# First query weights loaded right behind x, mixtures computed by gate columns first, dummy products in TensorE's waits, a two-column copy moved to ScalarE

## What was changed

- The first chunk of the query weights (256 KB) is issued behind x and ahead of the constants, and the five constants of the first stage become one tensor of 264 columns; the causal tile is spread over four heads by a broadcast in ScalarE's copy. The uniform tile is filled by a memset and not loaded.
- A mixture's gate and expert columns (138) become a small weight block of their own, split during the cross-attention stage ahead, as are the up weights. The head products of a tile are computed first, the 512 dense columns behind them, in the PSUM bank in which the up products then add. The gate chain runs tile by tile, with the shift by the maximum in the exponential's bias and ties told by a floor of the smallest normal number.
- x1 splits its weights one step earlier, so that the last batch (the dense weights of f1) is split within its loop.
- `spin` issues dummy products of 512 columns into an unused bank at 18 places: 9, 2, 2, 2 and four times 2 in a0, 11 and 3 at the end of x0, 3 and 2 in f0, 6, 2, 2 and 3 in a1, 2 and 2 in x1, 9, 3 and 2 in f1.
- In a1 the copy of two columns of the low part is made by ScalarE instead of VectorE.

```diff
@@ -66,6 +66,13 @@
     pass
 
 
+def spin(k, bank, n):
+
+    for _ in range(n):
+        k.nc.tensor.matmul(bank[:].rearrange("p (a n) -> p a n", n=P), k.uniform[:],
+                           k.uniform[:].unsqueeze(1).to_broadcast([P, KT, P]), start=True, stop=True)
+
+
 class Stream:
...
@@ -124,10 +131,12 @@
 
                     sp.wait_ge(*self.used[before])
             if b == 0:
-                sp.dma_start(self.raw[:, 0, 0:1], src[:, 0:1]).then_inc(self.first, 16)
                 sp.dma_start(self.raw[:, 0, 1:], src[:, 1:]).then_inc(self.arrived[0], 16)
             else:
                 sp.dma_start(self.raw[:, b % self.RAW], src).then_inc(self.arrived[b % self.RAW], 16)
+
+    def load_first(self, sp):
+        sp.dma_start(self.raw[:, 0, 0:1], self.batches[0][1][:, 0:1]).then_inc(self.first, 16)
 
...
@@ -346,16 +356,15 @@
         sp.dma_start(kvraw, a["a0_wkv"]).then_inc(m.kv_in, 16)
         for kts, arrived in zip(halves(), x_in):
             sp.dma_start(xraw[:, kts], a["xT"][:, kts]).then_inc(arrived, 16)
-        for dst, src in ((cols[:, 0:NCH], a["a0_bq"]), (cols[:, NCH:NCH + 1], a["a0_bkv"]),
-                         (cols[:, NCH + 1:], a["stack"]), (k.ident[:], a["identity"]), (caus_f[:], a["causal4"])):
-            sp.dma_start(dst, src).then_inc(m.cst, 16)
+        w.load_first(sp)
+        sp.dma_start(k.first[:], a["first"]).then_inc(m.cst, 16)
 
     def load_late(sp):
         for dst, src in ((bo_b[:], a["a0_bo"].partition_broadcast(P)),
                          (k.acc[:], a["x"].rearrange("(t p) d -> p t d", p=P))):
             sp.dma_start(dst, src).then_inc(m.cst2, 16)
 
-    CST = 16 * 5
+    CST = 16
 
...
@@ -547,6 +556,7 @@
 
     def tensor(pe, context_keys):
 
+        spin(k, XB, 9)
         pe.wait_ge(m.kv_lo, 1)
...
+        spin(k, XB, 2)
         query(0)
+        spin(k, TB[0], 2)
         pe.wait_ge(m.kv_done, 1)
         for t in range(NT):
             last = nc.tensor.transpose(OB[0][:, t * P:(t + 1) * P], kv[:, t * P:(t + 1) * P], k.ident[:])
         last.then_inc(m.vt_ready, 1)
         pe.wait_ge(m.picks, 2)
         stack(0, 0)
+        spin(k, TB[0], 2)
         pe.wait_ge(m.cst_split, 2)
 
         def scores(u):
@@ -628,6 +641,8 @@
         scores(0)
         stack(0, 1)
         for u in range(UB + 6):
+            if u < 4:
+                spin(k, TB[1], 2)
             if u + 1 < UB:
                 scores(u + 1)
...
                 project(pe, u - 1)
+        pe.wait_ge(m.q_sq, NT * X0_GROUPS)
+        spin(k, QB[0], 11)
         probabilities(pe, X0_GROUPS - 1)
+        spin(k, QB[0], 3)
         project(pe, X0_GROUPS - 1)
 
...
+            if u == 2:
+                small.high(act, 0)
+                small.high(act, 1)
         probabilities_high(act, X0_GROUPS - 1)
 
...
+            if u in (2, 3):
+                small.low(pool, u - 2)
 
 
...
+def mixture_parts(stack, k, tag, inputs):
+
+    nc = k.nc
+    (graw, uraw, _, _, _), loaded = inputs
+
+    def sb(name, shape):
+        return stack.enter_context(nc.sbuf_tensor(f"{tag}_{name}", shape, R))
+
+    gh, gl, uh, ul = sb("gh", [P, KT, HEAD]), sb("gl", [P, KT, HEAD]), sb("uh", [P, D]), sb("ul", [P, D])
+    splits = ((graw, gh, gl), (uraw, uh, ul))
+    m = semaphores(k, tag + "p", "w_hi w_lo")
+
+    def high(act, i):
+        raw, rounded, _ = splits[i]
+        act.wait_ge(loaded, 64)
+        nc.scalar.activation(rounded[:], raw[:], ACT.Copy).then_inc(m.w_hi, 1)
+
+    def low(pool, i):
+        raw, rounded, rest = splits[i]
+        pool.wait_ge(m.w_hi, i + 1)
+        nc.gpsimd.tensor_tensor(rest[:], raw[:], f32(rounded[:]), ALU.subtract).then_inc(m.w_lo, 1)
+
+    return Parts(gh, gl, uh, ul, high, low, m.w_lo)
+
+
+def mixture(own, k, tag, a, inputs, small, before, norm, rows, tiles, banks, thresholded, beside):
 
...
+    def exponentials(act, t):
+        act.wait_ge(m.nmax_done, t + 1)
+        nc.scalar.activation(e[:, t], logits(t), ACT.Exp, bias=nmax[:, t:t + 1]).then_inc(m.exp_done, 1)
+
+    def raised_high(act, t):
+        act.wait_ge(m.ht_ready, t + 1)
+        nc.scalar.activation(hth[:, t], HB[t][:, 0:P], ACT.Copy, scale=SCALING).then_inc(m.ht_hi, 1)
 
     def scalar(act):
...
-        for raw, high, _ in splits:
-            nc.scalar.activation(high[:], raw[:], ACT.Copy).then_inc(m.w_hi, 1)
+        norm.high(act, 0)
+        exponentials(act, 0)
+        if thresholded:
+            act.wait_ge(m.nthr_done, 1)
+            nc.scalar.activation(ez[:], GB[0][:, ER + NE:ER + NE + 1], ACT.Exp, bias=nthr[:],
+                                 scale=-1.0).then_inc(m.ez_done, 1)
+        if tiles > 1:
+            norm.high(act, 1)
+        if tiles > 1:
+            exponentials(act, 1)
...
-        act.wait_ge(m.ht_ready, 1)
-        nc.scalar.activation(hth[:], HB[:, 0:tiles * P], ACT.Copy).then_inc(m.ht_hi, 1)
...
+    def largest(dve, t):
+        dve.wait_ge(m.head_ready, t + 1)
+        nc.vector.tensor_reduce(nmax[:, t:t + 1], logits(t), AX.X, ALU.max, negate=True).then_inc(m.nmax_done, 1)
+
+    def raised_low(dve, t):
+        dve.wait_ge(m.ht_hi, t + 1)
+        nc.vector.scalar_tensor_tensor(htl[:, t], HB[t][:, 0:P], SCALING, f32(hth[:, t]), ALU.mult,
+                                       ALU.subtract).then_inc(m.ht_lo, 1)
+
+    def top_two(dve, t):
+
+        LINKS = 6
+        at = t * LINKS
+        dve.wait_ge(m.exp_done, t + 1)
+        own = e[:, t].unsqueeze(2).to_broadcast([P, NE, NE])
+        other = e[:, t].unsqueeze(1).to_broadcast([P, NE, NE])
+        nc.vector.tensor_tensor(diff[:, t], other, own, ALU.subtract).then_inc(m.link, 1)
+        dve.wait_ge(m.link, at + 1)
+        nc.vector.tensor_tensor(more[:, t], diff[:, t], floor[:], ALU.is_gt).then_inc(m.link, 1)
+        dve.wait_ge(m.link, at + 2)
+        nc.vector.tensor_reduce(over[:, t], more[:, t], AX.X, ALU.add).then_inc(m.link, 1)
+        dve.wait_ge(m.link, at + 3)
+        nc.vector.scalar_tensor_tensor(rank[:, t], over[:, t], 1.5, e[:, t], ALU.is_lt, ALU.mult).then_inc(m.link, 1)
+        dve.wait_ge(m.link, at + 4)
+        nc.vector.tensor_reduce(total[:, t:t + 1], rank[:, t], AX.X, ALU.add).then_inc(m.link, 1)
+        dve.wait_ge(m.link, at + 5)
+        nc.vector.reciprocal(inv[:, t:t + 1], total[:, t:t + 1]).then_inc(m.link, 1)
+        dve.wait_ge(m.link, at + LINKS)
+
...
+        nc.vector.scalar_tensor_tensor(total[:], over_sum[:], 0.0, over_sum[:], ALU.is_equal, ALU.add).then_inc(m.link, 1)
+        dve.wait_ge(m.link, 8)
+        nc.vector.reciprocal(inv[:], total[:]).then_inc(m.link, 1)
+        dve.wait_ge(m.link, 9)
+
+    def weighted(dve, t):
+        nc.vector.scalar_tensor_tensor(experts(hw[:, t]), experts(GB[t][:, 0:ER]), inv[:, t:t + 1],
+                                       rank[:, t].unsqueeze(2).to_broadcast([P, NE, RANK]), ALU.mult,
+                                       ALU.mult).then_inc(m.hw_done, 1)
+
...
+            weighted(dve, 0)
+            raised_low(dve, 0)
+            return
+        before.output(dve, 0)
+        norm.moments(dve, 0)
+        norm.normalise(dve, 0)
+        before.output(dve, 1)
+        norm.moments(dve, 1)
+        norm.low(dve, 0)
+        norm.normalise(dve, 1)
+        largest(dve, 0)
+        norm.low(dve, 1)
+        dve.wait_ge(loaded, 64)
+        top_two(dve, 0)
+        weighted(dve, 0)
+        largest(dve, 1)
+        raised_low(dve, 0)
+        top_two(dve, 1)
...
+    def output(dve, t):
+        dve.wait_ge(m.bias_done, t + 1)
+        dve.wait_ge(m.y_ready, t + 1)
+        nc.vector.tensor_tensor(rows[:, t], YB[t][:], rows[:, t], ALU.add).then_inc(m.y_done, 1)
+
+    def tensor(pe):
...
+        def head(t, then=None):
+            return norm.products(pe, t, GB[t][:, 0:HEAD], [(gh[:, kt], gl[:, kt]) for kt in range(KT)], then)
+
+        def base(t):
+            tok = slice(t * P, (t + 1) * P)
+            products(nc, YB[t][:], [(k.xh[:, kt, tok], k.xl[:, kt, tok], *w.parts(weights, kt)) for kt in range(KT)],
+                     stop=False).then_inc(m.base_ready, 1)
+
+        def raise_weighted(t):
+            pe.wait_ge(m.hw_done, t + 1)
+            nc.tensor.transpose(HB[t][:, 0:P], hw[:, t], k.ident[:]).then_inc(m.ht_ready, 1)
+
+        def up(t):
+            pe.wait_ge(m.ht_lo, t + 1)
+            products(nc, YB[t][:], [(hth[:, t], htl[:, t], uh[:], ul[:])], start=False).then_inc(m.y_ready, 1)
+
+        spin(k, spare, 9 if thresholded else 3)
+        norm.transpose(pe, 0)
+        spin(k, spare, 3 if thresholded else 2)
+        pe.wait_ge(small.made, 2)
+        head(0).then_inc(m.head_ready, 1)
+        if tiles > 1:
+            norm.transpose(pe, 1)
+        w.wait(pe, weights)
+        base(0)
+        if tiles > 1:
+            head(1).then_inc(m.head_ready, 1)
+            raise_weighted(0)
+            base(1)
+            up(0)
+            raise_weighted(1)
+            up(1)
         else:
-            for t in range(tiles):
-                dve.wait_ge(m.a_ready, t + 1)
```

(122 more changed lines are left out.)

116 lines of the change are left out of this document (42 added, 74 removed).

## The program it belongs to

```python
def _layernorm(x, axis=-1, eps=1e-05):
    m = jnp.mean(x, axis=axis, keepdims=True)
    v = jnp.var(x, axis=axis, keepdims=True)
    return (x - m) / jnp.sqrt(v + eps)
    def _L0_ffn_ref(x, W_base, b_base, W_gate, A, B):
        BATCH, TOK, DIM, OUT = (4, 256, 512, 512)
        E, R, TOP_K = (8, 16, 2)
        SCALING = 16.0 / R
        result = jnp.einsum('bnd,od->bno', x, W_base) + b_base
        logits = jnp.einsum('bnd,ed->bne', x, W_gate)
        probs = jax.nn.softmax(logits.astype(jnp.float32), axis=-1)
        top_p, top_i = jax.lax.top_k(probs, TOP_K)
        top_p = top_p / jnp.sum(top_p, axis=-1, keepdims=True)
        top_p = top_p.astype(x.dtype)
        route_w = jnp.sum(jax.nn.one_hot(top_i, E, dtype=x.dtype) * top_p[..., None], axis=-2)
        h = jnp.einsum('bnd,erd->bner', x, A)
        hw = h * route_w[..., None]
        delta = jnp.einsum('bner,eor->bno', hw, B)
        return result + delta * SCALING

    def _L1_ffn_ref(x, W_base, b_base, W_gate, W_thr, b_thr, A_w, B_w):
        B, S, D, O, E, R = (4, 256, 512, 512, 8, 16)
        SCALING = 32.0 / 16.0
        MAX_THRESHOLD = 0.125
        base = jnp.einsum('bsd,od->bso', x, W_base) + b_base
        xf = x.reshape(-1, D)
        gate = jax.nn.softmax(xf @ W_gate.T, axis=-1)
        thr = jax.nn.sigmoid(xf @ W_thr + b_thr[0]) * MAX_THRESHOLD
        adapted = gate - thr[:, None]
        selected = (adapted >= 0).astype(x.dtype)
        w = adapted * selected
        wsum = jnp.sum(w, axis=-1, keepdims=True)
        wsum = jnp.where(wsum == 0, jnp.ones_like(wsum), wsum)
        w = w / wsum
        h = jnp.einsum('nd,erd->ner', xf, A_w)
        moe = jnp.einsum('ner,ne,eor->no', h, w, B_w) * SCALING
        return base + moe.reshape(base.shape)

    x = _layernorm(x + _L0_attn_ref(x, ...), axis=-1)
    x = _layernorm(x + _L0_xattn_ref(x, ctx_4096, mask_1x1xSxS2_ff0, ...), axis=-1)
    x = _layernorm(x + _L0_ffn_ref(x, ...), axis=-1)
    x = _layernorm(x + _L1_attn_ref(x, ...), axis=-1)
    x = _layernorm(x + _L1_xattn_ref(x, ctx_4096, ...), axis=-1)
    x = _layernorm(x + _L1_ffn_ref(x, ...), axis=-1)
```

## The kernel as it stood

| stretch of the span, us | what runs in it | PE busy us | granted clock |
|---|---|---|---|
| 0 to 12 | loads, keys and values of a0 | 12.00 (mostly open waits) | 1.00 |
| 12 to 30 | first queries and scores of a0 | 12.95 | 0.62 |
| 84 to 107 | start of x0 | 20.53 | 1.00 |
| 107 to 186 | x0 | 79.00 | 1.00 |
| 186 to 215 | end of x0 | 19.59 | 0.88 |
| 215 to 232 | f0 | 9.51 | 0.80 |
| 232 to 247 | norm and values of a1 | 12.83 | 0.89 |
| 280 to 386 | a1 | 100.81 | 0.98 |
| 408 to 500 | x1 | 92.00 | 1.00 |
| 500 to 532 | end of x1, f1, last norm, store | 19.45 | 0.79 |

### Its profile

How to read it: one execution, slowest core, us unless ns; L and a number is a source line. 1 busy time by engine, 2 the same in 40 slices (tenths; PEclk the granted TensorE clock), 3 DMA queues, 4 the chain that set the end, 5 groups by cost and what they waited for, 6 DMA issues and landing times.

```text
span 532.2 us, 8486 instructions; the slowest of 8 cores (526.3 to 532.2 us)
## 1 busy us (share of the span) xinstructions
PE 470.2 (88%) x2982; PEld 393.0 (74%) x2982; DVE 278.2 (52%) x609; ACT 289.8 (54%) x793; POOL 316.4 (59%) x281
## 2 busy tenths in 40 slices
PE   2779998899999975669998999999879999999964
PEld 2757665677777744449997999988657999999843
DVE  1278725465555564662467564656544354454524
ACT  2488714655555551223685667576802476566630
POOL 1088945565555592730396787877921196665961
PEclk9599999999999997969998999999999999999986
DMA  7994110894444453000046424233340264441000
GB/s 180 336 250 123 45 75 0 276 347 170 158 158 159 155 202 118 0 0 1 2 142 254 159 81 159 89 150 128 120 148 1 80 217 180 159 163 76 2 0 20
DMA packets 12825, 67.60 MB, mean 127 GB/s; under 512 B 2672, under 2 KB 3184, under 8 KB 5232
## 3 DMA queue, kind: packets, MB, share of 16 engines
q1 hardware_dynamic: 12784, 67.06, 37.4%
HBM read 66.80 MB, written 0.26 MB: 126 GB/s over the span
## 4 chain that ended last, share of the span: by engine, by line
PE 66%; DVE 13%; ACT 7%; POOL 6%; issue 5%; DMA 3%; SPq 1%; POOLq 0%; ACTq 0%; DVEq 0%
PE bank L54 42%; PE bank L1748 5%; POOL w_low L164 4%; PE bank L803 2%; ACT w_high L150 2%; PE bank L795 2%; PE bank L1770 2%; DMA w_raw<-in_a_wq 2%; DVE a_ol L1426 1%; DMA w_raw<-in_x_wq 1%; PE bank L623 1%; PE bank L258 1%; PE bank L608 1%; PE bank L264 1%; PE bank L259 1%
## 5 line engine op out<-in xcount | busy, mean ns | idle before, releaser
L164 POOL TENSOR_TENSOR w_low<-w_raw,w_high 128x512 fp32r<-128x512 f32 x159 | 204.0, 1306 | 44.1 <-ACT w_high L150 44.1
L150 ACT ACTIVATE w_high<-w_raw 128x512 fp32r<-128x512 f32 x152 | 87.0, 631 | 7.5 <-DMA w_raw<-in_a_wq 5.1
L54 PE MATMUL bank<-xT_high,w_high 128*128 128x256 f32 (+1 forms) x176 | 51.5, 293 | 4.2 <-DVE w_low L167 4.1
L1298 POOL TENSOR_TENSOR a_pb<-a_pb,a_rinv 128x512 f32<-128x512 f32 (+1 forms) x32 | 25.8, 827 | 42.8 <-DVE a_rinv L1413 42.7
L54 PE MATMUL bank<-xT_high,w_low 128*128 128x256 f32 (+1 forms) x176 | 50.9, 289 | 0.0
L54 PE MATMUL bank<-xT_low,w_high 128*128 128x256 f32 (+1 forms) x176 | 50.9, 289 | 0.0
L1602 POOL TENSOR_TENSOR x_pb<-x_pb,x_rinv 128x640 f32<-128x640 f32 x16 | 20.1, 1254 | 37.5 <-DVE x_rinv L1711 37.5
L1351 ACT ACTIVATE a_pb<-bank,a_nmax 128x256 f32<-128x256 f32 x64 | 26.4, 417 | 25.7 <-DVE a_nmax L1405 24.5
L54 PEld LDWEIGHTS bank<-xT_high,w_high 128*128 128x128 f32 x176 | 34.2, 194 | 5.3 <-DVE w_low L167 4.4
L54 PE MATMUL bank<-w_high,a_oh 128*128 128x512 f32 x72 | 30.8, 427 | 6.7 <-DVE a_ol L1427 5.9
L54 PEld LDWEIGHTS bank<-xT_low,w_high 128*128 128x128 f32 x176 | 34.3, 195 | 0.1
(11 more groups left out here) (280 smaller groups left out, 1352.9 us busy)
## 6 DMA issues: line engine op xcount, KB each, us to landing
w_raw<-in_x_wq SPq DMA_DIRECT2D x16, 1024.0 KB, 6.0
w_raw<-in_x_wo SPq DMA_DIRECT2D x16, 1024.0 KB, 5.4
w_raw<-in_a_wo SPq DMA_DIRECT2D x9, 1024.0 KB, 4.9
w_raw<-in_a_wq SPq DMA_DIRECT2D x8, 1024.0 KB, 6.2
w_raw<-in_x_wk SPq DMA_DIRECT2D x3, 1024.0 KB, 17.4
w_raw<-in_x_wv SPq DMA_DIRECT2D x3, 1024.0 KB, 4.9
w_raw<-in_f_w SPq DMA_DIRECT2D x2, 1024.0 KB, 5.7
w_raw<-in_a_wk SPq DMA_DIRECT2D x1, 1024.0 KB, 4.9
```

The costliest lines, as they stand in the source:

```text
L54: last = nc.tensor.matmul(out, lhsT, rhs, start=start and i == 0, stop=stop and i == len(passes) - 1, skip_group_check=cover)
L150: self.nc.scalar.activation(self.high[:, slot, c], raw, ACT.Copy).then_inc(self.m.high_act, 1)
L164: self.nc.gpsimd.tensor_tensor(self.low[:, slot, c], raw, f32(self.high[:, slot, c]), ALU.subtract).then_inc(self.m.low_pool, 1)
L1298: last = nc.gpsimd.tensor_tensor(pv, pv, rinv[:, p % 2, :, q:q + 1].to_broadcast([P, 2, S - q * P]), ALU.mult)
```

## Expected

TensorE was taken to bound most of the kernel, the change acting in gaps between stages. Terms 4+2+5.5+1.5+6.5+1+5+1+1 made 27.5 us, taken as 25 for new waits: 509 us, between 500 and 519.

## Timing with the edit

Change in run time: -3.9%.

The kernel after the change takes 511.99 us (median of four runs, 511.17 to 513.20) against 534.0 us in the runs beside it: the ratio is 0.9605, with a 95% interval of 0.9585 to 0.9625. That is 22.0 us less, or 4%. The profiled execution took 511.79 us, with spans of 505.8 to 509.9 us on the eight cores.

The account below looks back on a forecast made before the run.

Parts of the forecast that it names:

- new waits that were not named: Whole kernel: new waits will appear behind those removed, so 25 us is taken instead of the sum of 27.5.
- The dummies, counted as 4.5 us: Gaps between stages: clock rising sooner at the start 2 us, full clock behind the first mixture 1.5, L0's cross-attention 1.
- The term of 1 us for the end of L0's cross-attention: Before the last probabilities of L0's cross-attention: dummies fit in a wait and give back 1 us of clock.
- the 15 us wait: L0's cross-attention, before the last probabilities: a 15 us wait in which the dummies were said to fit.
- The query weights, counted as 4 us: Start: first query weights issued ahead of five constants, about 2 us earlier, with less data in front; 4 us.
- The copy, counted as 7.5 us: L1's self-attention: two-column copy moves from VectorE to ScalarE, which has room; 6.5 us, and 1 at the stage's end.
- The first mixture, counted as 5.5 us: First mixture: gate needs only 138 columns, narrow products replace wide ones, the two tiles chained; output add 5.5 us less.
- The last mixture and the norm ahead of it, counted as 6 us: Second mixture: small weights already split, base products beside gate chain, 5 us; reciprocal root not queued behind GpSimd splits, 1.
- The rival: 73 dummies, 16 us at full clock, delay real products; moved GpSimd splits hold up probabilities; 546 us; slower given 0.02.

## Afterwards

### Why the prediction was right, and which of its terms were wrong

The prediction was 509 us with a range of 500 to 519, and the kernel took 511.99 us against 534.0 before. Direction, size and the places of the gain were right; several terms of the sum were not, and their errors partly cancelled: too little for the clock, too much for the loads and the copy. Summed by stage, the terms came to 27.5 us and the stages gave 22.5: 4.0 of 6 at the start, 1.6 of 1 in L0's cross-attention, 5.0 of 5.5 in the first mixture, 7.6 of 9 in L1's self-attention and 4.3 of 6 behind it. That 509 lay only 3 us off is in part luck, as 2.5 us had been taken off for new waits that were not named.

**The main cause.** Of the 22.0 us the largest single part is TensorE's clock in the gaps between stages. With the 73 dummy products taken out of the new kernel it took 521.71 us, 8.7 to 9.7 us more; the mean granted clock of the eight cores was 0.97 instead of 0.99, and the first dense products of the last stage started 0.43 us apart instead of 0.23. Put alone into the old kernel, 71 of them gave 7.2 us. The second part is the two-column copy of L1's self-attention: back on VectorE it cost 4.4 to 5.0 us. The third is that GpSimd no longer splits weights during the first mixture's gate chain: without that wait the new kernel took 1.9 to 2.65 us more, and the wait alone made the old kernel 2.9 to 3.6 us faster. The fourth is the new arrangement of the last mixture and of the splits ahead of it: without dummies that stage takes 13.5 us against 16.2 before, 2.8 us less, and the cross-attention ahead of it 1.1 us more. These four come to 17 to 19 us. The order of the first loads gives 1.3 us at most, and the remainder was not separated.

**The dummies, counted as 4.5 us (2 at the start, 1.5 behind the first mixture, 1 before it), are worth about 9.** The granted clock was 0.62 at the start and 0.80 and 0.89 around the first mixture, and those places were counted; the 0.79 of the last 32 us was not. Left out as a term of their own were the two mixtures, where the dummies give 1.9 and 2.2 us. In the old kernel the last stage's first products started 0.43 us apart from 516.16 on, so the cost could have been read from the trace. The Trainium skill, in "TensorE: Matmul & The Clock Gate", section "Wait — 56ns, not 53.3ns?", gives a start-to-start of 426.7 ns for 512 columns at 1.2 GHz and 215.7 at 2.4; by its figures a dozen such products take an estimated 2.5 us more at the lower clock. The traces agree at the lower clock, with 0.43 us; at the higher one the products of the last stage start 0.23 us apart, a little more. The term of 1 us for the end of L0's cross-attention measured 1.3 with the dummies taken out, but the 15 us wait that it named is not in the trace: TensorE runs products for most of that time, and stands still for 3.91 us ahead of the last probabilities, here in the timeline of the old kernel:

```profile
201.67 1.12 PE L780 MATMUL bank<-ident,x_pb 128*128 128x128 f32 x4 [3.91 <-POOL x_pb L1014]
```

**The query weights, counted as 4 us for their earlier landing, gave less.** The step that failed is that less data in front would shorten the flight of a load issued earlier: it took 8.03 us from an issue at 2.11, and 8.07 from one at 4.45 (by the median of the cores 7.5 and 6.8). So the landing moved by 1.7 us on the median core and the first product by 1.3. The whole first stage became 4.0 us shorter, and the prediction had 6 for it; without dummies it is 2.9 shorter. With constants in five loads in front again the new kernel took 513.26 us, 0.6 to 1.3 more, with overlapping intervals, and its first stage 1.1 more. That is the price of the order alone, as these loads were smaller than the old ones (132 KB against 324). No run separates the other 1.8 us of the first stage.

**The copy, counted as 7.5 us, is worth 4.4 to 5.0.** Mechanism and place were right. The term took the copy's 4.87 us from the chain of waits as time that TensorE would get back. But TensorE had other work queued. In the timeline of the old kernel the first product behind the copy, the copy itself and GpSimd beside it read:

```profile
285.60 0.47 PE L54 MATMUL bank<-w_high,a_oh 128*128 128x512 f32 x1 [2.15 <-DVE a_ol L1427]
...
279.91 4.95 DVE L1426 CAST a_ol<-a_vml 128x2 fp32r<-128x2 f32 x1
...
279.84 2.55 POOL L164 TENSOR_TENSOR w_low<-w_raw,w_high 128x512 fp32r<-128x512 f32 x2
281.09 3.75 POOL L164 TENSOR_TENSOR w_low<-w_raw,w_high 128x512 fp32r<-128x512 f32 x3
```

TensorE stood still for 2.15 us, in brackets in the first row, and then ran 18 products in 5.63 us instead of 3.85. That is 3.9 us where the prediction had 6.5, and between two fixed points of the slowest cores (values of that stage, last block of 18 products) the new kernel gained 3.8. With the copy back on VectorE in the new kernel, TensorE's waits behind all these copies came to 5.7 us against 1.7 without, and one core on which the long copy took only 1.25 us was 2.2 us shorter in that stage than most of the others. The bracket and the clock lost behind it, and not the length of the waiting instruction, are what removing it pays.

**The first mixture, counted as 5.5 us, gave 5.0, in part for a reason that the prediction did not name.** It credited the narrow gate products ahead of the wide ones. But much of the old stage's time was in VectorE's comparisons, which took 1.23 to 1.35 us beside GpSimd's splits and 0.28 to 0.29 us once those were held back in the old kernel; that wait alone shortened the stage from 23.2 to 19.2 us. The new order without that wait took 20.2, of which the dummies' part is up to 1.9. So each gives a part, they overlap, and the term's size was right in part by luck.

**The last mixture and the norm ahead of it, counted as 6 us, gave 5.0 less 0.7.** The reciprocal root no longer waits for splits on GpSimd: it starts 0.08 us behind its input instead of 1.2. The gate chain and the outputs give the rest, of which the clock is 2.2. The cross-attention ahead, into which the splits moved, is 0.7 us longer (1.1 core by core); the runs do not say why, since it is 0.3 us shorter than before with the dummies alone and 1.1 longer with everything but them.

**The other side.** The rival was that 73 dummies of 0.21 us or more (15.3 us by that figure, and not 16) would delay real products, and that splits moved into the attention stages would hold up probabilities, up to 546 us. The dummies delay little: in the new kernel they give 1.1 to 2.3 us in five of the six stages and cost nothing in L1's cross-attention. Of the moved splits only the 0.7 to 1.1 us of that stage may be a cost. One new wait did come, in the first mixture, from moving work together. VectorE's normalisation of the second tile now runs beside GpSimd's bias add, in the timeline of the new kernel:

```profile
207.74 1.49 DVE L227 TENSOR_SCALAR acc<-acc,n_mv,n_rs 128x512 f32<-128x512 f32 x1
...
207.67 1.27 POOL L1130 TENSOR_TENSOR acc<-acc,f_bias 128x512 f32<-128x512 f32 x1
```

It took 1.49 us, against 0.54 us for the first tile of the same norm, and the second transposition waits for it.

### What to carry to other kernels

Price a removed wait by the idle time of the engine that bounds the stage, plus what its clock loses afterwards; its own length was too high a price here (4.87 us on the chain, for 2.15 us of idle time and 1.8 of clock). Where the bounding engine idles a few microseconds between stages, look for products at twice their usual spacing behind each gap: dummy products in those gaps gave 7 to 10 us of 534 here. When small VectorE operations take a microsecond, look at what GpSimd does at that moment before shortening the arithmetic: one wait that put its splits behind the chain gave 4.0 us, where the rewritten stage with the same wait gave 5.0. And look at all cores before trusting one: whether the copy waited 1.25 or 4.95 us differed between cores that ran the same program.

### What the runs showed of the hardware

A copy of 128 x 2 elements on VectorE took 0.17 us at best and 4.95 at worst. The longest last as long as GpSimd's unbroken run: 279.91 to 284.86 beside four splits that ended at 284.84, and in the run with the copy put back 268.25 to 273.19 beside four that ended at 273.16. The Trainium skill, in "SBUF — State Buffer", section "Who interferes with whom", has VectorE and GpSimd share a pair of ports as an exclusive lock: a copy, a cast or a `tensor_scalar` between SBUF tensors can take it, an operation with two SBUF inputs contends with GpSimd's reads, and whoever comes first holds it for the whole instruction. The traces agree on which operations are hit (the cast, the normalisation, the comparisons of two SBUF tensors; the reduction behind the comparisons took 0.29 us beside the splits and 0.29 without them). On the length they show both outcomes: the cast waited through four back-to-back GpSimd instructions on all cores of the old kernel and on seven of eight with the copy put back, and for one of them, 1.25 us, on the eighth, where GpSimd had begun 0.09 us ahead of it as on the slowest core. What decides between the two is not shown.

The granted clock is not the same on the eight cores in the same stretch: in the old kernel it was 0.50 on core 1 and 1.00 on cores 3 and 7 between 15 and 20 us, with 3.50 us of products on the first and 3.47 us on each of the others.
